# Order of the first loads and of the first three groups in a block-diagonal graph attention kernel

**Profile.** How to read it: one execution, slowest core, us unless ns; L and a number is a source line. 1 busy time by engine, 2 the same in 40 slices (tenths; PEclk the granted TensorE clock), 3 DMA queues, 4 the chain that set the end, 5 groups by cost and what they waited for, 6 DMA issues and landing times. The chain is left out here.

```text
span 188.4 us, 4529 instructions
## 1 busy us (share of the span) xinstructions
PE 168.9 (90%) x1009; PEld 127.0 (67%) x1009; DVE 163.2 (87%) x1007; ACT 161.4 (86%) x619; POOL 139.7 (74%) x236
## 2 busy tenths in 40 slices
PE   2859899999999999999999999999999999999400
PEld 1345677778777777777877777877777777777200
DVE  1485479999999999999999999999999999877780
ACT  2355799999999999999999999999999999988621
POOL 4233566688888888888988888888888888984633
PEclk9978999999999999999999999999999999999955
DMA  4889996778777657667665666676735111131113
GB/s 109 217 199 213 207 221 174 187 221 217 210 214 196 193 158 208 188 165 192 169 171 168 189 189 186 197 195 186 207 117 167 56 56 36 37 100 61 56 56 111
DMA packets 70075, 30.12 MB, mean 160 GB/s; under 512 B 20000, under 2 KB 70048, under 8 KB 70048
## 3 DMA queue, kind: packets, MB, share of 16 engines
q1 hardware_dynamic: 68480, 29.31, 59.3%
q10 hardware_dynamic: 1568, 0.53, 1.2%
HBM read 21.43 MB, written 8.39 MB: 158 GB/s over the span
## 5 line engine op out<-in xcount | busy, mean ns | idle before, releaser
L243 POOL TENSOR_SCALAR o<-r,rstd,nmr 128x128 f32<-128x128 f32 x96 | 41.9, 452 | 7.8 <-DVE nmr L353 7.7
L614 PEld LDWEIGHTS sx_ps<-pT,x 128*128 128x128 f32 x256 | 34.2, 195 | 15.9 <-issue 15.8
L235 POOL TENSOR_TENSOR u<-x,b_bc 128x512 f32<-128x512 f32 x32 | 40.8, 1276 | 0.0
L229 POOL TENSOR_TENSOR score<-score,smax 128x256 f32<-128x256 f32 x32 | 19.6, 612 | 25.8 <-DVE smax L298 25.8
L639 PE MATMUL z_ps<-W3c,y 128*128 128x128 f32 x256 | 37.0, 288 | 1.7 <-ACT y L515 1.7
L361 DVE SCALAR_TENSOR_TENSOR z_ps<-z_ps,rstd,g_bc 128x128 f32<-128x128 f32 x128 | 36.2, 351 | 0.2
L523 ACT ACTIVATE sq_junk<-z_ps 128x128 f32<-128x128 f32 x128 | 33.6, 276 | 1.9 <-PE z_ps L639 1.6
L614 PE MATMUL sx_ps<-pT,x 128*128 128x128 f32 x256 | 34.7, 280 | 0.5 <-ACT pT L496 0.5
L639 PEld LDWEIGHTS z_ps<-W3c,y 128*128 128x128 f32 x256 | 31.0, 191 | 6.1 <-ACT y L515 1.8
L633 PEld LDWEIGHTS z_ps<-Wc,sx 128*128 128x128 f32 x256 | 33.6, 192 | 1.5 <-issue 0.3
L289 DVE CUSTOM_DVE_ANT_0 e_junk<-xe,own_ps 128x128 f32<-128x128 f32 x128 | 32.9, 280 | 1.1 <-DMA xe<-in_x 1.1
(11 more groups left out here) (65 smaller groups left out, 238.7 us busy)
## 6 DMA issues: line engine op xcount, KB each, us to landing
x<-in_x SPq DMA_DIRECT2D x32, 256.0 KB, 3.2
out<-o SPq DMA_DIRECT2D x32, 256.0 KB, 3.2
xe<-in_x SPq DMA_DIRECT2D x63, 128.0 KB, 3.4
adj<-in_adj SPq DMA_DIRECT2D x64, 64.0 KB, 2.9
W_sb<-in_L_gnn_W ACTq DMA_DIRECT2D x3, 64.0 KB, 3.2
xe<-in_x ACTq DMA_DIRECT2D x1, 128.0 KB, 3.0
W_sb<-in_L_gnn_W SPq DMA_DIRECT2D x1, 64.0 KB, 1.9
b_bc<-in_L_gnn_b ACTq DMA_DIRECT2D x1, 64.0 KB, 4.2
```

The lines of the kernel that those rows point to most:

```text
L235: pool.tensor_tensor(u[g % 4][:, :, :], xt[g % RING][:, :, :], each_tile(b_bc), ALU.add).then_inc(u_made, 1)
L243: last = pool.tensor_scalar(o[g % RING][:, s, :], r[g % RING][:, s, :], rstd[(g + 1) % RING][:, 1, s:s + 1], nmr[g % RING][:, s:s + 1], op ...
L614: last = T.matmul(sx_ps[:, s * P:(s + 1) * P], xt[g % RING][:, s, :], pT[g % 2][:, s, :, :].rearrange("p t i -> p (t i)"), start=True, sto ...
```

**Timings so far.**

| what | value |
|---|---|
| time, median of 3 | 190.91 us (190.34 to 191.31) |
| profiled execution, its own time | 190.18 us |
| its span | 188.4 us |
| TensorE (PE) busy | 168.9 us, 90% |
| VectorE (DVE) busy | 163.2 us, 87% |
| ScalarE (ACT) busy | 161.4 us, 86% |
| GpSimd (POOL) busy | 139.7 us, 74% |
| mean granted TensorE clock | 0.966 |

**Computes.**

```python
Wh = h @ W
Whc = Wh.reshape(B, C, k, Fd)                       # k = 64, C = 32
e = leaky(jnp.squeeze(Whc @ a, -1), 0.2)
blocks = adj.reshape(B, C, k, C, k)[:, idx, :, idx, :]   # diagonal blocks
scores = softmax(blocks * e[..., :, None], axis=-1)
out = jnp.einsum('bcij,bcjf->bcif', scores, Whc)
y = leaky(out @ W1 + b1, 0.01)
y = leaky(y @ W2 + b2, 0.01)
y = y @ W3 + b3
z = y + out
z = (z - mean(z)) / sqrt(var(z) + 1e-5) * ln_g + ln_b
x = layernorm(x + z)
```

**Patch.** The second half of group 0's adjacency is issued by ScalarE behind the second half of xe, ahead of W1; SyncE issues the first half alone. W2, b1 and b2 are issued behind the first `leaky_e`, and ln_b and ln_g behind `leaky_e(2)`. GpSimd takes `scores(1)` between the shift and the probabilities of group 0. VectorE takes the sums of group 1 between the maximum and the exponential sums of group 0. On ScalarE `third_bias`, `prob_copy`, `hidden_1(0)` and `leaky_e(2)` change their places. TensorE transposes group 1 before layer 1 of group 0, with 6, 3 and 2 filler products where there were 8, 2 and 2.

```diff
--- before.py
+++ after.py
@@ -161,18 +161,21 @@
 
         @block.sync
         def _(sync):
+            def halves_of(g):
+
+                return range(2 if g else 1)
+
             def load_xe(g):
                 if real(g):
                     wait(sync, e_summed, g - RING)
-
-                    for t in range(2 if g else 1):
+                    for t in halves_of(g):
                         sync.dma_start(xe[g % RING][BLK * t:BLK * t + BLK, :, :],
                                        half_rows_of(g, t)).then_inc(xe_loaded[g % RING], 16)
 
             def load_adj(g):
                 if real(g):
                     wait(sync, scaled, g - RING)
-                    for t in range(2):
+                    for t in halves_of(g):
                         sync.dma_start(at[g % RING][BLK * t:BLK * t + BLK, :, :],
                                        blocks_of(g, t)).then_inc(adj_loaded[g % RING], 16)
 
@@ -245,10 +248,15 @@
                                                   op0=ALU.mult, op1=ALU.add)
                     last.then_inc(o_pool_made, 1)
 
-            for g in range(3):
-                scores(g)
-                shifted_scores(g)
-                probabilities(g)
+            scores(0)
+            shifted_scores(0)
+            scores(1)
+            probabilities(0)
+            shifted_scores(1)
+            probabilities(1)
+            scores(2)
+            shifted_scores(2)
+            probabilities(2)
             scores(3)
             shifted_scores(3)
             for n in range(1, LAST):
@@ -406,16 +414,16 @@
             e_half(0, 1)
             centre(0, W_sb, Wc, Wc_made)
             maxima(0)
+            e_half(1, 0)
+            e_half(1, 1)
             exp_sums(0)
             inverses(0)
-            e_half(1, 0)
-            e_half(1, 1)
+            maxima(1)
             third_bias_parts()
-            maxima(1)
+            exp_sums(1)
+            inverses(1)
             third_bias_rows()
             e_half(2, 0)
-            exp_sums(1)
-            inverses(1)
             e_half(2, 1)
             maxima(2)
             e_half(3, 0)
@@ -455,11 +463,11 @@
             S = nc.scalar
             act.dma_start(a_sb[:, :], a[:, :]).then_inc(wa_loaded, 16)
             act.dma_start(xe[0][BLK:P, 0:TG, :], half_rows_of(0, 1)).then_inc(xe_loaded[0], 16)
+            act.dma_start(at[0][BLK:P, :, :], blocks_of(0, 1)).then_inc(adj_loaded[0], 16)
+            act.preload_act_table_set("natural_log_exp_and_others")
             act.dma_start(W1_sb[:, :], W1[:, :]).then_inc(w1_loaded, 16)
-            act.preload_act_table_set("natural_log_exp_and_others")
             act.dma_start(b3_bc[:, :], everywhere(b3)).then_inc(b3_loaded, 16)
-            for dst, src in ((W3_sb, W3), (W2_sb, W2), (b1_sb, column(b1)), (b2_sb, column(b2))):
-                act.dma_start(dst[:, :], src[:, :]).then_inc(w_loaded, 16)
+            act.dma_start(W3_sb[:, :], W3[:, :]).then_inc(w_loaded, 16)
             act.wait_ge(const_made, 8)
 
             def third_weights():
@@ -551,21 +559,23 @@
                                  scale=rstd[(g + 1) % RING][:, 1, s:s + 1], bias=nmr[g % RING][:, s:s + 1]).then_inc(o_act_made, 1)
 
             leaky_e(0)
-            third_bias()
+            for dst, src in ((W2_sb, W2), (b1_sb, column(b1)), (b2_sb, column(b2))):
+                act.dma_start(dst[:, :], src[:, :]).then_inc(w_loaded, 16)
             exponentials(0)
+            leaky_e(1)
             act.wait_ge(ww1_done, 1)
             S.activation(WW1[:, :], y2_ps[:, 0:F], ACT.Copy).then_inc(ww1_made, 1)
+            third_bias()
+            prob_copy(0)
+            exponentials(1)
+            sx_copy(0)
+            act.wait_ge(w_loaded, 16 * 4)
+            third_weights()
+            prob_copy(1)
+            hidden_1(0)
+            leaky_e(2)
             for dst, src in ((b_bc, ln_b), (g_bc, ln_g)):
                 act.dma_start(dst[:, :], everywhere(src)).then_inc(b_loaded, 16)
-            leaky_e(1)
-            prob_copy(0)
-            act.wait_ge(w_loaded, 16 * 4)
-            third_weights()
-            exponentials(1)
-            sx_copy(0)
-            leaky_e(2)
-            hidden_1(0)
-            prob_copy(1)
             exponentials(2)
             leaky_e(3)
             for n in range(1, LAST):
@@ -640,14 +650,14 @@
                                         start=False, stop=s == TG - 1)
                     last.then_inc(z_done, 1)
 
-            keep_busy(8)
+            keep_busy(6)
             turn(0)
-            keep_busy(2)
+            keep_busy(3)
             attend(0)
+            turn(1)
             keep_busy(2)
             pe.wait_ge(ww1_made, 1)
             layer_1(0)
-            turn(1)
             pe.wait_ge(Wc_made, 1)
             pe.wait_ge(b3_made, 3)
             z_of_sx(0)
```

**Estimate beforehand.** TensorE was taken as busy from 25 us on, so only the prologue's hand-over counts: a loss of 1.2 to 1.6 us, less up to half a microsecond from the front, summed to +1.1 us: 192.0 us, range 190.4 to 193.5.

**Effect.** Slower: a run takes 0.86% more time than it did.

The changed kernel took 194.55 us, median of 13 runs (191.28 to 195.99), against 190.54 us (190.32 to 191.31) for the kernel before in 13 runs beside it. The ratio is 1.0086 with a 95% interval of 1.0059 to 1.0113. That ratio rests on the three of the thirteen executions that took 191.28 to 192.69 us (mean granted clock 0.976), since the other ten, 194.25 to 195.99 us (0.959 to 0.970), lie more than 1.5% above the fastest. Four more executions of the changed kernel, beside the experiments, gave 194.71 us, ratio 1.0229 (1.0187 to 1.0271). The change made the kernel slower, by 4.0 us in the medians.

The account below looks back on a forecast made before the run.

**Why the forecast had the direction and the cause right, and the size too small.**

The forecast was +1.1 us (192.0), range 190.4 to 193.5, slower as the likeliest way out. The median of all runs was 194.55 us against 190.54, a loss of 4.0 us and above the range; by the ratio of 1.0086, which is +1.6 us, it lies inside. That is luck in part: both executions of this kernel that were traced (194.97 and 193.84 us) lie above the range, and three of its terms missed.

**The main cause** is the place of one small instruction on ScalarE. The leaky slope of e of group 2 takes 0.2 us. It starts a chain over GpSimd, VectorE and ScalarE, and the second layer's activation of group 0, on which TensorE's first z waits, stands at the end of that chain. The change puts the slope behind the first layer's activation of group 0, and so behind whatever holds up layer 1. With the slope's old place alone put back in the changed kernel the time was 191.31 us against 194.71 (1.45 and 4.4 us above the old kernel beside each). With the slope in the old kernel put behind that activation, and behind the copy of group 1's probabilities as in the change, it was 192.25 us against 189.86.

- *TensorE is busy all the time once the loop runs, so only the hand-over out of the prologue counts.* Right. Both kernels took 5.02 to 5.03 us a group in the loop, but for one, and the shift of the second group's activation (24.70 to 29.28, 4.58 us) is nearly all of the 4.8 us by which the profiled span grew.
- *The adjacency on two queues brings the first score from 7.39 to about 6.5.* Right: 6.31.
- *About half of that is given back in front, and group 1 gains 2 us.* Too kind. VectorE stood 1.22 us for xe of group 1 and GpSimd 2.53 us for e_lk and adj of group 1 ahead of work of group 0 that was ready, and group 0's probabilities came 0.83 us later than before (11.17 for 10.34), those of group 1 only 0.5 us earlier (14.58 for 15.07). With both orders put back the probabilities of group 0 came at 9.22, and the kernel still took 194.33 us. There layer 1 still stood behind the transposes of group 1 (next step).
- *Layer 1 comes at most half a microsecond before its old place, its activation at 15.9 to 16.4, the slope (e_lk) of group 2 at 16.6 to 17.1.* This is the term that was mis-sized. The activation ran at 18.26 and e_lk of group 2 came at 18.85, so e_lk lost 3.43 us where 1.2 to 1.7 were forecast. Its place behind the activation is 1.5 us of that, as forecast. The other 1.9 us are layer 1 itself: it started at 16.59 in place of 15.22, and its two products took 1.63 us in place of 1.10. It started late because all that stands ahead of it now hangs on group 1's loads: group 0's probabilities come behind group 1's score, their copy for TensorE behind e_lk of group 1, and layer 1 behind the transposes of group 1. TensorE's first transposes began at 11.84 in place of 11.01, which is 0.8 of the 1.4 us, and the rest was lost between them and layer 1. The forecast named these orders, but took the gains in front to outweigh them. In three other traces with these orders in front, VectorE could start on xe of group 1 at 8.16, 8.66 and 10.05, and layer 1 of group 0 started at 15.07, 15.32 and 16.76. Also missed was the copy of group 1's probabilities (0.75 us), which now stands ahead of the activation. In the old kernel with this order of ScalarE alone it moved the activation from 16.36 to 17.38, although layer 1 had not moved (15.23); in the changed kernel's first trace layer 1 ended later than the copy, so there it added nothing.
- *From there to the second layer's activation 4.0 us, which the change does not shorten.* Nearly right: 3.74 us.
- *The second layer's activation of group 0 moves to 20.6 to 21.1.* It moved to 22.59, through the mis-sized term above. Where group 1's loads landed early, in the trace of the changed kernel with fillers behind layer 2, layer 1 ran at 15.07 for 1.10 us and this activation at 20.89, inside the forecast. Taking the 1.70 us off the 193.84 us of an execution without the half clock gives an estimate of 192.1 us. That would explain why the thirteen executions lie so far apart (191.28 to 195.99), but only one of them was traced, so it is not shown.
- *The sum had no term for what TensorE does after it has stood idle.* A longer wait for z (2.32 us, before 0.89) was followed by a granted clock of 0.50 from 25 to 28 us, and the next group took 6.69 us in place of 5.25. In another execution of the same kernel, with the activation at 22.59 as well, the clock stayed up and the next group took 5.37 us; that difference is 1.32 us.

The Trainium skill, page "TensorE: Matmul & The Clock Gate", Part 1, states that throttled is the default and that activity releases it, and calls the number of slow products at a kernel's start variable from run to run. The traces show such a difference between runs behind an idle time too: of two executions of one kernel with nearly the same idle time (2.32 and 2.39 us) one has the half clock and the other not.

What stays open: with the slope put back the changed kernel still took 1.45 us more than the old one (ratio 1.0074), and its trace stands 0.44 us later than the old one's at the second layer's activation of group 0, 0.56 at that of group 1 and 0.9 at the end of the span. Which of the loads, TensorE's new order or the fillers causes this was not separated. Whether fillers keep the clock up is likewise not settled: with five of them in the gap the time was 192.90 us and no half clock was recorded, but the front of that run was quicker as well.

**What to carry to other kernels.**

In a hand-ordered prologue, follow the small instruction that starts another group's chain, not the large ones: 0.2 us of work cost 2.4 us when it was moved behind another group's copy and an activation. It also made the end hang on everything that holds up that activation, here the landing of another group's loads. When one group's work is put ahead of another's, list everything that the engine now has to pass before it, with each item's own wait, and start from the time at which the last of them is released. Where a new wait leaves TensorE idle for as long as here (2.3 us), add the chance of a stretch at half clock to the sum; here it was worth 1.3 us.

**What the runs showed of the hardware.**

TensorE's clock after an idle stretch is not the same from run to run. After 2.3 to 2.4 us without products it fell to half in the changed kernel's first trace and in that with the front's orders put back, and stayed up in its second trace and in the old kernel with the late slope (2.39 us). In the two traces where it fell, layer 1's two products a few microseconds earlier had been slow too (1.63 and 1.50 us); in the two others they took 1.10 us.

The recorded clock does not always tell the whole. In the changed kernel's first trace the windows from 12 to 18 us record a granted clock of 1.00, and yet layer 1's two products there took 1.63 us, as against 1.65 us for the same two at 24.37, mostly at a recorded 0.50, and 1.10 us at 16.76 in the second trace. The Trainium skill, page "TensorE: Matmul & The Clock Gate", in the section "Seeing it yourself", warns that the clock's events in a trace can be unreliable; the products' own durations bear this out here, and are the better witness.

The landing of the second group's loads varied by more than the change gained. VectorE could start on xe of group 1 at 8.60 in one trace of the changed kernel and at 10.05 in the other, while the changed loads brought the first score forward by 1.08 us (7.39 to 6.31). The old kernel read these loads at 10.18 without waiting for them.
